# Adjacency-masked attention and graph layer: the reciprocal denominators are spread by ScalarE, and the five engines' orders of work are laid out again

### What is the reference?

```python
def reference(x, adj, ...):                      # x (32, 256, 256), adj (256, 256)
    h = maximum(layernorm(x), 0)
    q, k, v = (split_heads(h @ W.T + b) for W, b in ((Wq, bq), (Wk, bk), (Wv, bv)))
    scores = einsum('bhqd,bhkd->bhqk', q, k) / sqrt(32)
    attn = softmax(where(adj == 0, -inf, scores), axis=-1)
    x = x + merge_heads(einsum('bhqk,bhkd->bhqd', attn, v)) @ Wo.T + bo
    h = maximum(layernorm(x), 0)
    a = adj.astype(float)
    out = a.sum(1)[None, :, None] * (h @ Wi.T + b1) + einsum('ij,bjo->bio', a, h @ Wj.T)
    return x + out
```

### Which lines change?

ScalarE gets a new task, `spread_reciprocals`, which writes the whole RDX tile of a graph with one activation copy of the broadcast reciprocals. VectorE's `denominators` keeps only the reciprocal, whose output now lies in the order of RDX; its two copies are gone. The order of the tasks in the steps of SyncE, GpSimd, ScalarE, VectorE and TensorE is another, the tasks stand at other distances from each other (`AHEAD` 3 in place of 1, `BEHIND` 6 in place of 5), and the PSUM banks are given out anew, with the waits that follow from it. The left-out lines only rename semaphores (`dve_rd` goes, `rdx_ok` comes).

```diff
--- before.py
+++ after.py
@@ -77,7 +77,7 @@
         PR = two("PR", [P, H, TT, N])
         MN = two("MN", [P, H, TT])
         DEN = two("DEN", [P, H, TT])
-        RD = two("RD", [P, H, TT])
+        RD = two("RD", [P, TT, H, 1])
         RDX = two("RDX", [P, TT, H, HD])
         RS = sb("RS", [P, FC, N])
         PT = two("PT", [P, H // 2, 2, 2 * N])
@@ -95,10 +95,10 @@
 
 
         banks = ps("banks", [P, 8, 2, N])
-        S_ps = [banks[:, i] for i in (4, 0, 2, 3, 6, 4, 5, 7)]
-        T_ps = [banks[:, 4:6:1], banks[:, 6:8:1], banks[:, 2:4:1], banks[:, 6:8:1]]
+        S_ps = [banks[:, i] for i in (0, 7, 2, 6, 3, 2, 0, 1)]
+        T_ps = [banks[:, 0:2:1], banks[:, 0:2:1], banks[:, 0:2:1], banks[:, 4:6:1]]
         Q_ps, K_ps, V_ps, O_ps, Y_ps, MJ_ps, MI_ps, A_ps = (
-            banks[:, i] for i in (0, 1, 1, 1, 6, 0, 3, 4))
+            banks[:, i] for i in (5, 4, 7, 6, 3, 5, 4, 6))
 
         def halves(b):
             return banks[:, b:b + 2, 0]
@@ -112,7 +112,7 @@
         def by_halves(dst):
             return dst.rearrange("p c (t g i) -> p g (c t) i", t=TT, g=2)
 
-        HT_ps, R_ps, GT_ps = (halves(i) for i in (2, 6, 4))
+        HT_ps, R_ps, GT_ps = (halves(i) for i in (2, 4, 2))
 
         qk_loaded, adj_loaded, ident_loaded, rest_loaded, setup_dve, hi_ok, split_ok, zeros_set, setup_pool = (
             sem(n) for n in ("qk_loaded", "adj_loaded", "ident_loaded", "rest_loaded", "setup_dve", "hi_ok", "split_ok", "zeros_set", "setup_pool"))
...
@@ -135,7 +135,7 @@
         SETUP_DVE = 7
         SETUP_POOL = 1
         WARM_UP = 24
-        AHEAD, BEHIND = 1, 5
+        AHEAD, BEHIND = 3, 6
 
         def wait(eng, s, value):
             if isinstance(value, int) and value <= 0:
@@ -152,7 +152,7 @@
             def at_register(i, base):
                 return lambda k: (2 * i + (base + k), i + (base + k) // 2, (base + k) % 2)
 
-            first = 10
+            first = 11
             pairs = (B - AHEAD - first) // 2
             for g in range(-AHEAD, first):
                 step(at_number(g))
@@ -205,9 +205,9 @@
                 sp.dma_start(out_t[n], OUT[p]).then_inc(stored[p], N_DMA)
 
             def step(at):
-                run(load_x, at(+1))
                 run(load_residual, at(-1))
                 run(store, at(-5))
+                run(load_x, at(+3))
 
             pipeline(sp, step)
             for i in range(2):
@@ -274,13 +274,13 @@
                 pool.tensor_tensor(X1B[p][:], X1[p][:], deg_bias[:], ALU.add).then_inc(x1b_ok, 1)
 
             def step(at):
-                run(rsqrt_2, at(-5))
-                run(norm_2, at(-5))
-                run(rsqrt_1, at(-1))
+                run(norm_1, at(+0))
+                run(attended_lo, at(-4))
                 run(add_deg_bias, at(-5))
-                run(norm_1, at(-1))
-                run(attended_lo, at(-4))
-                run(add_out_bias, at(-3))
+                run(rsqrt_2, at(-4))
+                run(norm_2, at(-4))
+                run(rsqrt_1, at(+1))
+                run(add_out_bias, at(-2))
 
             pipeline(pool, step)
 
@@ -339,6 +339,12 @@
                     last = act.activation(K[p][:, 0, c], K_ps[:, c], ACT.Identity, bias=bk_s[:, c:c + 1])
                 last.then_inc(khi_ok, 1)
 
+            def spread_reciprocals(n, half, p):
+                act.wait_ge(rd_ok, n + 1)
+
+                wait(act, r_mm, n - 1)
+                act.activation(RDX[p][:], RD[p][:].to_broadcast([P, TT, H, HD]), ACT.Copy).then_inc(rdx_ok, 1)
+
             def copy_denominators(n, half, p):
                 act.wait_ge(r_mm, n + 1)
 
@@ -364,25 +370,26 @@
                 act.activation(MJ[p][:, 0], MJ_ps, ACT.Copy).then_inc(mjhi_ok, 1)
 
             def step(at):
-                run(k_hi, at(-3))
+                run(exps, at(-5), 7)
+                run(exps, at(-4), 0)
+                run(q_hi, at(-3))
+                run(copy_probs, at(-5), 1)
+                run(exps, at(-4), 1)
+                run(spread_reciprocals, at(-5))
+                run(input_hi, at(-2))
+                run(copy_probs, at(-5), 2)
+                run(copy_probs, at(-5), 3)
+                run(hidden_hi, at(-6))
                 run(copy_probs, at(-4), 0)
-                run(input_hi, at(-2))
-                run(copy_probs, at(-4), 1)
-                run(q_hi, at(-3))
+                run(copy_denominators, at(-5))
+                run(exps, at(-4), 2)
+                run(attended_hi, at(-5))
+                run(exps, at(-4), 3)
+                run(neighbours_hi, at(-6))
+                run(exps, at(-4), 4)
+                run(exps, at(-4), 5)
+                run(k_hi, at(-2))
                 run(exps, at(-4), 6)
-                run(exps, at(-4), 7)
-                run(hidden_hi, at(-5))
-                run(copy_probs, at(-4), 2)
-                run(copy_probs, at(-4), 3)
-                run(copy_denominators, at(-4))
-                run(exps, at(-3), 0)
-                run(attended_hi, at(-4))
-                run(exps, at(-3), 1)
-                run(exps, at(-3), 2)
-                run(neighbours_hi, at(-5))
-                run(exps, at(-3), 3)
-                run(exps, at(-3), 4)
-                run(exps, at(-3), 5)
 
             pipeline(act, step)
 
@@ -485,13 +492,9 @@
 
             def denominators(n, half, p):
                 dve.wait_ge(exp_ok, H * (n + 1))
-                dve.reciprocal(RD[p][:], DEN[p][:]).then_inc(dve_rd, 1)
-                dve.wait_ge(dve_rd, n + 1)
-
-                wait(dve, r_mm, n - 1)
-                for t in range(TT):
-                    last = dve.tensor_copy(RDX[p][:, t], RD[p][:, :, t:t + 1].to_broadcast([P, H, HD]))
-                last.then_inc(rd_ok, 1)
+
+                wait(dve, rdx_ok, n - 1)
+                dve.reciprocal(RD[p].rearrange("p t h a -> p h (t a)"), DEN[p][:]).then_inc(rd_ok, 1)
 
             def normalise(n, half, p):
                 dve.wait_ge(r_ok, n + 1)
@@ -540,27 +543,27 @@
                 dve.tensor_tensor(OUT[p], A_ps, MIB[p], ALU.add).then_inc(out_ok, 1)
 
             def step(at):
-                run(q_lo, at(-3))
-                run(copy_v, at(-3))
-                run(denominators, at(-4))
-                run(hidden_lo, at(-5))
+                run(normalise, at(-5))
+                run(row_minima, at(-4), 4)
+                run(row_minima, at(-4), 5)
+                run(row_minima, at(-4), 6)
+                run(row_minima, at(-4), 7)
+                run(neighbours_lo, at(-6))
                 run(row_minima, at(-3), 0)
                 run(row_minima, at(-3), 1)
-                run(normalise, at(-4))
                 run(row_minima, at(-3), 2)
+                run(k_lo, at(-2))
+                run(add_input, at(-5))
+                run(statistics_2, at(-5))
                 run(row_minima, at(-3), 3)
-                run(row_minima, at(-3), 4)
-                run(row_minima, at(-3), 5)
-                run(row_minima, at(-3), 6)
-                run(neighbours_lo, at(-5))
-                run(row_minima, at(-3), 7)
-                run(add_own, at(-5))
-                run(add_input, at(-4))
-                run(statistics_2, at(-4))
-                run(statistics_1, at(+0))
-                run(k_lo, at(-2))
+                run(q_lo, at(-2))
+                run(add_own, at(-6))
+                run(denominators, at(-4))
+                run(add_aggregate, at(-6))
                 run(input_lo, at(-1))
-                run(add_aggregate, at(-5))
+                run(copy_v, at(-3))
+                run(hidden_lo, at(-5))
+                run(statistics_1, at(+1))
 
             pipeline(dve, step)
 
@@ -618,7 +621,7 @@
 
             def turn_input(n, half, p):
                 pe.wait_ge(xn1_ok, n + 1)
-                bank_read(n, ((min_ok, -2, 2, 8), (mib_ok, -4)), ((ht_ok, -1), (min_ok, -2, 3, 8), (pt_ok, -3, 2, 4)))
+                bank_read(n, ((min_ok, -2, 2, 8), (x1_ok, -4)), ((gt_ok, -5), (ht_ok, -1), (min_ok, -3, 4, 8), (min_ok, -3, 5, 8)))
                 stand_alone(pe, pe_passed)
                 turn_halves(HT_ps, XN[p], ht_mm)
 
@@ -626,21 +629,21 @@
                 if is_first(n):
                     pe.wait_ge(split_ok, 2)
                 pe.wait_ge(ht_ok, n + 1)
-                bank_read(n, ((mj_ok, -3),), ((min_ok, -1, 1, 8), (qlo_ok, -1)))
+                bank_read(n, ((mj_ok, -4),), ((pt_ok, -3, 3, 4), (qlo_ok, -1), (r_ok, -3)))
                 by_feature(feature_rows_in_halves(Q_ps), wq, HT[p], q_mm)
 
             def project_k(n, half, p):
                 if is_first(n):
                     pe.wait_ge(split_ok, 1)
                 pe.wait_ge(ht_ok, n + 1)
-                bank_read(n, ((of_ok, -2),), ((klo_ok, -1), (v_ok, -1)))
+                bank_read(n, ((r_ok, -3),), ((klo_ok, -1), (mib_ok, -5), (pt_ok, -3, 3, 4)))
                 by_feature(feature_rows(K_ps), wk, HT[p], k_mm)
 
             def project_v(n, half, p):
                 if is_first(n):
```

(67 more changed lines are left out.)

### What does the profiler show before the change?

The page is one execution under the profiler, slowest core; times in us unless marked ns, Lnnn a source line. Parts: engine busy times, 40 slices in busy tenths (PEclk is TensorE's granted clock), DMA queues, the critical chain, the costliest instruction groups (busy, mean ns, idle before and its releaser), DMA issues.

```text
span 623.7 us, 22894 instructions
## 1 busy us (share of the span) xinstructions
PE 566.6 (91%) x7984; PEld 496.6 (80%) x7984; DVE 512.5 (82%) x1839; ACT 516.4 (83%) x1447; POOL 343.5 (55%) x357
## 2 busy tenths in 40 slices
PE   7679999999999999999999999999999999999874
PEld 7658888888888888778888777788878788888753
DVE  5867889888888988888898888889888888977841
ACT  2689889888888988888898888889888888999830
POOL 5336565556656555665655566565556656553332
PEclk9889999999999999999999999999999999999987
DMA  7101111100111110011111011111101111111001
GB/s 242 41 3 36 36 52 53 53 31 24 53 50 50 50 50 25 25 50 50 50 50 50 17 33 50 50 50 50 50 10 41 50 52 53 37 36 37 18 19 34
DMA packets 28687, 28.36 MB, mean 45 GB/s; under 512 B 1760, under 2 KB 28512, under 8 KB 28640
## 3 DMA queue, kind: packets, MB, share of 16 engines
q1 hardware_dynamic: 28640, 27.73, 14.5%
HBM read 19.34 MB, written 8.39 MB: 44 GB/s over the span
## 4 chain that ended last, share of the span: by engine, by line
PE 52%; DVE 22%; issue 13%; ACT 7%; POOL 5%; POOLq 1%; DVEq 0%; ACTq 0%
PE banks L588 16%; PE banks L581 9%; PE banks L658 8%; DVE PR L398 7%; PE banks L690 6%; PE banks L679 5%; PE banks L603 4%; ACT PT L316 3%; ACT PR L307 3%; POOL XN L264 2%; PE banks L734 2%; DVE RDX L493 2%; DVE Q L409 2%; DVE GT L519 2%; POOL rs L256 2%
## 5 line engine op out<-in xcount | busy, mean ns | idle before, releaser
L307 ACT ACTIVATE PR<-PR,MN 128x256 f32<-128x256 f32 x512 | 253.9, 505 | 6.3 <-DVE MN L398 4.6
L398 DVE CUSTOM_DVE_ANT_0 PR<-banks,mask 128x256 f32<-128x256 f32 x512 | 183.3, 420 | 52.0 <-PE banks L658 52.0
L316 ACT ACTIVATE PT<-banks 128x1024 f32<-128x1024 f32 x128 | 128.0, 1027 | 0.6
L307 ACT ACTIVATION_READ_ACCUMULATOR PR<-PR,MN 128x1 f32 x512 | 100.6, 196 | 0.0
L248 POOL TENSOR_TENSOR OT<-OF,OT 128x512 fp32r<-128x512 f32 x32 | 41.3, 1292 | 105.7 <-ACT OT L352 105.7
L658 PEld LDWEIGHTS banks<-K,Q 32*128 32x128 f32 x1536 | 51.3, 188 | 51.2 <-ACT PT L316 27.1
L679 PE MATMUL banks<-idn,PR 64*128 64x64 f32 x2048 | 83.7, 225 | 4.9 <-issue 2.6
L658 PE MATMUL banks<-K,Q 32*128 32x256 f32 x1536 | 64.2, 298 | 23.2 <-DVE GT L519 13.9
L235 POOL TENSOR_SCALAR XN<-X,mv,rs 128x256 f32<-128x256 f32 x64 | 83.7, 1314 | 0.9 <-POOL rs L227 0.9
L264 POOL TENSOR_SCALAR XN<-X,mv,rs 128x256 f32<-128x256 f32 x64 | 78.1, 1230 | 8.6 <-POOL rs L256 8.6
L679 PEld LDWEIGHTS banks<-idn,PR 64*128 64x128 f32 x2048 | 73.0, 138 | 9.7 <-issue 5.4
(11 more groups left out here) (65 smaller groups left out, 1055.4 us busy)
## 6 DMA issues: line engine op xcount, KB each, us to landing
X<-in_x SPq DMA_DIRECT2D x32, 256.0 KB, 3.5
XB<-in_x SPq DMA_DIRECT2D x32, 256.0 KB, 2.8
out<-other_raw SPq DMA_DIRECT2D x32, 256.0 KB, 2.9
other_raw<-in_other_weights SPq DMA_DIRECT2D x1, 1024.0 KB, 7.5
qk_raw<-in_qk_weights SPq DMA_DIRECT2D x1, 512.0 KB, 3.8
adj_both<-in_adjacency SPq DMA_DIRECT2D x1, 512.0 KB, 4.6
rows<-in_bias_rows SPq DMA_DIRECT2D x1, 384.0 KB, 8.8
idn<-in_ident SPq DMA_DIRECT2D x1, 64.0 KB, 3.5
```

Source lines behind the costliest of these rows:

```text
L307: last = act.activation(PR[p][:, h, t], PR[p][:, h, t], ACT.Exp, scale=-1.0, bias=MN[p][:, h, t:t + 1], accum_out=DEN[p][:, h, t:t + 1])
L316: act.activation(PT[p][:, u], T_ps[u].rearrange("p g h n -> p g (h n)"), ACT.Copy).then_inc(pt_ok, 1)
L398: last = dve.tensor_tensor_reduce(out=PR[p][:, h, t], in0=S_ps[h][:, t], in1=mask[:, t], scale=1.0, scalar=3e38, op0=ALU.add, op1=ALU.min, ...
```

### How long did it take before?

| | |
|---|---|
| median of 3 runs | 626.97 us (624.84 to 627.53) |
| profiled execution, its own time | 625.6 us |
| span in its profile | 623.7 us, mean granted TensorE clock 0.984 |
| TensorE matmul busy | 566.6 us (91%) |
| ScalarE busy | 516.4 us (83%) |
| VectorE busy | 512.5 us (82%) |
| GpSimd busy | 343.5 us (55%) |

### What was predicted before the run?

The prediction took TensorE as the bound: a graph goes from 18.0 to about 17.4 us, saving 0.6 us on each of 31 graphs, 18.6 us, with fill and drain unchanged. It forecast 608 us, 596 to 627 in 8 cases of 10.

### What happened to the run time?

The kernel now needs 5.1% less time.

The changed kernel took 594.48 us, median of 4 (593.39 to 595.11), against 626.44 us for the kernel before on the same chip: a ratio of 0.949 (95% interval 0.946 to 0.952), 32 us faster.

The account below looks back on a forecast made before the run.

Parts of the forecast that it names:

- TensorE sets the pace: Steady stretch: TensorE is the pacing engine, busy 188.5 of 200 us against ScalarE 175.7 and VectorE 174.7.
- 1.04 us of idle time a graph: TensorE's idle part of an 18.0 us graph, the largest of it before the first scores, waiting for GT's bank.
- taking 1.54 us of work off VectorE: VectorE's two RDX copies ahead of GT's low part: the change removes their 1.54 us a graph from VectorE.
- the wait for GT goes: First scores of a graph: TensorE's 1.00 us wait for GT's bank, behind VectorE's RDX copies, disappears.
- 0.3 to 0.5 us of new idle time a graph: Second half of the scores: TensorE waits for ScalarE's copies that free the shared banks, by durations laid end to end.
- The forecast period: Steady stretch: a graph takes about 17.4 us after the change, saving 0.6 us on each of 31 graphs.
- the sum: Durations laid end to end: TensorE's 17.0 us a graph plus 0.3 to 0.5 us idle, about 17.4.
- ScalarE, put at 16.4 us a graph: The spread's copy adds about 0.63 us to ScalarE's 15.8 us a graph, still below TensorE's 17.0.
- The way to the slower side: ScalarE runs late, its whole 0.63 us adding to old idle time: period 18.6, about 646 us; slower had chance 0.15.
- fill and drain stay within 3 us: Start and end of the run, outside the steady stretch: left as they are, within 3 us.

### Why the forecast had the right sign and missed the size

**The main cause.** The kernel before lost most of that time to a collision. In 29 of its 32 graphs GpSimd's addition of the degree bias (X1B, 1.28 us) was running when VectorE started its two copies of the reciprocals, and the pair ended 0.35 us after the addition, wherever in it the copies had started. So the pair took 1.46 to 1.60 us in the steady stretch, where it takes 0.49 us with the addition out of the way. GT's low part stood behind the copies, and TensorE's first scores behind GT, so TensorE was idle about 1 us a graph. The proof is a kernel in which all work, its engines and every order stayed as they were and only GpSimd's addition waited for the copies: 603.3 us against 627.0, 3.8% faster (ratio 0.958 to 0.965), a graph in 17.29 us in place of 18.02. That is 0.73 of the 1.14 us a graph that the change gave. The other 0.40 us came with the new order (16.89 us a graph), less 3.3 us at the start, where the first transposes of RDX come at 43.9 us in place of 40.6. With the addition held TensorE is busy 17.05 us and idle 0.24 us a graph; in the changed kernel it is busy 16.81 us and idle 0.08 us. So the smaller part of the 0.40 us is idle time and the larger is shorter busy time. Which of the many moves gives either, and why the same matmuls keep TensorE busy for less, was not taken apart.

**That TensorE sets the pace and its 1.04 us of idle time a graph was the prize: right, but it was not all of it.** After the change TensorE is busy 199.0 of 200 us. Counted from 100 to 500 us, its idle time went from 1.09 to 0.08 us a graph and its busy time from 16.93 to 16.81 us, which together make the 1.14 us.

**That the gain comes from taking 1.54 us of work off VectorE: wrong.** This step read a duration as a cost of the operation. Of the 1.54 us about 0.5 were copying and 1 us was waiting inside the instruction, which the profile counts as busy. The trace's row for these copies had the sign of it: a minimum of 279 ns, a median of 290 and a maximum of 1400. The new order with the spread left on VectorE took 594.0 us, the changed kernel 594.5: with the new order, moving the spread is worth nothing. There none of VectorE's copies starts under the addition, and none takes over 0.41 us. Without the new order the move alone brought the time to 607.7 us, which is less gain than from moving one line of VectorE's order, so that GT's low part comes ahead of the copies (601.0 us), or from holding the addition (603.3 us), with the spread left where it was.

**That the wait for GT goes: right, by another way than the one named.** The scores' idle time was 23.2 us in the whole run. It is 1.3 us with only the addition held, where the copies are short and still ahead of GT, and 1.2 and 1.3 us with GT ahead of short copies and ahead of long ones. With GT ahead of copies that took 1.28 us the kernel took 605.8 us, with short ones 601.0. So the full loss of 24 us needed both: long copies, and GT behind them.

**That 0.3 to 0.5 us of new idle time a graph would come from ScalarE's copies and the shared banks: mis-sized, and it is most of the miss.** The idle time was 0.08 us from all causes. In the step looked at, ScalarE finishes the copy that opens the chain 1.9 us before TensorE wants its bank, and the last one 0.13 us before the scores that wait for it start. The forecast period was 17.4 us against 16.89 measured. Of these 0.5 us about 0.3 are this idle time, and most of the rest is TensorE's busy time, which the sum kept at 17.0 us and which came to 16.81. Over 31 graphs that is 16 us, and less the 3.3 us more at the start it leaves 12.5 of the miss of 13.5 us, 608 against 594.5. ScalarE, put at 16.4 us a graph, came to 16.0. The concern itself was sound: with the spread done twice ScalarE's 0.63 us more added 0.42 us a graph (607.8 us), so by that estimate the chain has about 0.2 us to spare. The way to the slower side, the whole spread on top of the old idle time, did not come about, since the old idle time went with the collision.

**That fill and drain stay within 3 us: nearly.** The fill grew by 3.3 us, the drain did not change.

The Trainium skill, page "SBUF — State Buffer", section "Who interferes with whom", says that VectorE and GpSimd share one pair of ports to SBUF, that a VectorE copy in a 2-port mode takes that pair, and that of the two the one that starts later is blocked for the whole instruction of the other. By that rule a copy behind the addition of 1.28 us should end after it, and the trace agrees: the addition ended at 308.97 us and the pair of copies at 309.31, and in all 29 such graphs the pair ended 0.35 us after the addition. That the port is the reason is the account of the Trainium skill, and that these copies run in a 2-port mode no run here shows. The runs show that the copies wait for this addition to end, and what keeping the two apart saves.

### What carries over to other kernels?

Where one row shows a maximum several times its median, look at what another engine does beside the long ones before the cost of the operation goes into a sum; here 1 of 1.54 us was such a wait, and one wait put in on GpSimd gave three quarters (23.7 of 32 us) of what a new layout of all five engines did. When work moves to another engine and the order changes too, run each alone: the order alone gave all of it, and the move was free because ScalarE's fixed order had room for 0.63 us; a second 0.63 us cost 0.42 us a graph. The slack of a chain is found by doubling one of its pieces, not from an engine's busy share: ScalarE at 95% busy is idle 0.9 us a graph, and had some 0.2 us to spare.

### What did the hardware show beyond that?

Not every GpSimd instruction held VectorE's copies to its end. Under the `tensor_tensor` addition of 128x512, with two inputs in SBUF, a pair ended 0.35 us after the addition in all 29 cases. Under the `tensor_scalar` of the normalisation (128x256, one tensor input) it was otherwise. In the kernel before with GT's low part ahead of the copies, GpSimd's first of two such instructions and the pair of copies stand like this:

```profile
314.30 1.24 POOL L235 TENSOR_SCALAR XN<-X,mv,rs 128x256 f32<-128x256 f32 x1
314.57 0.64 DVE L493 COPY RDX<-RD 128x256 f32<-128x256 f32 x2
```

The copies start 0.27 us into the instruction and end at 315.21, 0.33 us before it does. The ten pairs of that run that start 0.25 to 0.31 us into it all end 0.33 to 0.34 us before its end, and take 0.58 to 0.66 us in place of 0.49. So they are held for a while, but not to the end. The rule of the Trainium skill (page "SBUF — State Buffer", section "Who interferes with whom"), a full block by whichever starts first, does not fit these pairs, and here the measurement decides. It does fit copies that start in the last 0.22 us of the same kind of instruction, as 28 pairs do in the kernel with the new order and the spread left on VectorE: they end 0.34 to 0.37 us after it. The next normalisation instruction then ends later: the two together took 2.59 us (313.85 to 316.44) in place of 2.45. What makes the difference between the addition and the normalisation was not tried.
